# Slots filled by scattering rows instead of gathering them, and turned by transposing transfers

## The chip, the cores and the metric

The kernel runs on one core of one Trainium2 chip. Every time is a device time in microseconds (us) of that core; of several runs the median is given. The profile is of one further execution.

## The reference, cut to what matters

A layer on x of shape (2, 1024, 256), which is 2048 tokens (rows) of 256 numbers, or 16 row tiles of 128:

```python
xn = layernorm(x)
s  = groupnorm(tanh(relu(rope(xn @ W_Q)) + hh_b)) * weight + bias      # then the last two axes swapped
idx, w = route(xn, Wr, br)          # 32 experts in 8 groups; 4 groups kept, then the best 6 experts a token
moe = sum over the 6 chosen experts e of w[e] * (relu(xn @ W1[e].T)**2 @ W2[e].T)
g  = silu(relu(xn @ Ws1.T)**2 @ Ws2.T + moe)
out = x + s * g
```

Which experts a token goes to is known only on the chip.

## The kernel before, in words

Four chunks of four row tiles. Six row tiles (all of chunk 0, two of chunk 1) are *dense*: every expert is computed for them and multiplied by a gate, which is zero where the expert isn't chosen. The other ten (NR = 10) are *routed*: each of their tokens takes six *slots*, one for each chosen expert. The slots are sorted by expert and padded to whole tiles of 128, TILES = 91 of them, and each slot tile is multiplied by the weights of one expert only. All products are float16 in three parts (high by high, high by low, low by high).

The work is a list of 80 units k. The first eight (EARLY = 8) are the shared experts. Then come dense units, one expert for four row tiles (or two experts for two), and 23 *slot units* of up to four slot tiles. Every engine walks the same list, each unit's second product two or three units behind its first. The sequence on every engine is written by loops over k. A unit's steps are: TensorE first product (`first`); relu (VectorE for dense units, where it also multiplies the gate; ScalarE for slot units); ScalarE square and high part; low part `low` (VectorE from k = 13 on, GpSimd before); TensorE second product; for slot units a copy from PSUM to a ring `ysb` in SBUF (`leave_slots`, VectorE mostly, one in four ScalarE), one copy for two slot tiles.

The order of the 80 units before: 8 early, 12 dense (LEAD = 12), 23 slot units with 6 dense ones strewn between, 31 dense.

How rows reach slots before. SyncE stores the routed chunks of normalised x, 1 KB a row, to the HBM table `xtab` (`store_xtab`). VectorE has computed for each token its six slot numbers (`slot`, line 1350); from these one-hot matrices (lines 1302 to 1307) and products on TensorE (`place`, line 892) give for each slot the number of its token (`ids`). GpSimd then fetches each slot tile by an indirect transfer of 128 rows (line 607, 91 of them, ring of eight). TensorE turns the tile with four transposes (line 909) and ScalarE copies the turned tiles from PSUM to `xt` (line 703). Results go by plain stores of two slot tiles from `ysb` to `ytab` in slot order (line 471, SyncE). When all are stored GpSimd gathers, for each routed row tile and each of its six choices, 128 rows of `ytab` by `slot` (line 617, 60 of them), and VectorE adds each, scaled by its weight, to the row tile (`add`, line 1284), two in each unit from LAST + 5 on, LAST being the last slot unit. A row tile whose sum is whole goes through silu (ScalarE, line 733), two operations on VectorE (`finish`, lines 1292 and 1295) and a store. `END` is two steps after the last `finish`.

Weights arrive in 17 steps of two experts. Their low part is made by GpSimd for the first eight steps (line 550), by VectorE for the other nine (`low_w`, line 1171).

Of the kernel before, what the change touches and what calls it, by code (L numbers as in the profile page):

```python
# [53 lines left out]
POOL_STEPS = 8  # L54
SCALED = 1
XRING = 8
TRING = 8
HP = 2
HRING = 4
YRING = 6  # L60
KRING = 6
AHEAD = 5
OHRING = 4
GRING = 3
LEAD = 12
# [7 lines left out]
MAGIC = 0x5F3759DF  # L73
NEWTON = 3
# [4 lines left out]
def units():  # L79

    early = [("dense", BLOCKS[0], u) for u in range(NS)]
    early += [("shared", c, u) for c in ROUTED_CHUNKS for u in range(NS)]
    dense = [("dense", BLOCKS[0], u) for u in range(NS, N)]
    dense += [("dense", c, u) for c in BLOCKS[1:] for u in range(0, N, experts_in(c))]
    out, n = list(early), LEAD
    out += dense[:LEAD]
    for g in range(GROUPS):
        out.append(("slots", g, 0))  # L90
        if g * 3 // 10 != (g + 1) * 3 // 10 and g < GROUPS - 4:
            out.append(dense[n])
            n += 1
    return out + dense[n:], len(early)


def build(nc, x, wts, wr, br, wq, hh_b, gn, cos, sin, consts, out, xtab, ytab, gtab):
    with ExitStack() as ctx:
# [21 lines left out]
        yk = stage[:, 0:KRING * D].rearrange("p (n d) -> p n d", d=D)  # L120
        late = stage[:, KRING * D:WRING * WSTEP * WCOLS].rearrange("p (n t d) -> p n t d", t=2, d=D)
# [6 lines left out]
        cst = sb("cst", [P, 3 * P + NT + E])  # L128
        ident = cst[:, 0:P]
        iota = cst[:, 2 * P:3 * P]  # L130
        row_id = cst[:, 3 * P:3 * P + NT]
# [64 lines left out]
        fa = sb("fa", [P, NR, K], F16)  # L196
        fb = sb("fb", [P, NR, K], F16)
        ids = sb("ids", [P, P], I32)
# [5 lines left out]
        xgt = sb("xgt", [P, (XRING + TRING) * 2 * D], F16)  # L204
        xg = xgt[:, 0:XRING * 2 * D].rearrange("p (a h d) -> p a h d", h=2, d=D)
        xt = xgt[:, XRING * 2 * D:(XRING + TRING) * 2 * D].rearrange("p (a h r) -> p a h r", h=2 * KC, r=P)
        hots = xgt[:, 0:2 * OHRING * P * K].rearrange("p (w s r k) -> p w s r k", w=2, k=K, r=P)
        wq_sb = xgt[:, 2 * OHRING * P * K:2 * OHRING * P * K + 2 * KC * D].bitcast(F32).rearrange("p (k d) -> p k d", d=D)
        spare = xgt[:, 2 * OHRING * P * K + 2 * KC * D:2 * OHRING * P * K + 2 * KC * D + 2 * P].bitcast(F32)

        xb = xgt[:, :].bitcast(F32).rearrange("p (j d) -> p j d", d=D)
        one_a = hots[:, 0]
        one_b = hots[:, 1]
# [21 lines left out]
        xtab_stored = sem("xtab_stored")  # L235
        gt_stored = sem("gt_stored")
        g_landed = [sem(f"g_landed{s}") for s in range(GRING)]
        xg_landed = [sem(f"xg_landed{s}") for s in range(XRING)]
# [31 lines left out]
        ids_ready = sem("ids_ready")  # L270
# [4 lines left out]
        t_done = sem("t_done")  # L275
        xt_copied = sem("xt_copied")
# [57 lines left out]
        Q_AT = lambda p: EARLY + LEAD - 1 + 3 * p  # L334
# [8 lines left out]
        WK_AT = lambda i: EARLY + LEAD + 3 + i  # L343
        assert SM_AT(PAIRS - 1) < NU and ROOT_AT(0) + NEWTON - 1 <= VAR_AT(HALF)
# [4 lines left out]
        ADD_AT = LAST + 5  # L349
        adds_by = lambda k: max(0, min(NR * K, 2 * (k - ADD_AT + 1)))  # L350

        def sums_at(j):

            pair = j // (2 * J) * J + j % J
            if j in ROUTED:
                whole = ADD_AT + K * (ROUTED.index(j) + 1) // 2
# [21 lines left out]

        PLACED = EARLY + NR // 2

# [7 lines left out]
        low_by_dve = lambda k: k >= PLACED  # L388
# [26 lines left out]
        for k in range(NU + 2):  # L415
            if k + 1 in leaves and UNITS[k + 1][0] == "slots" and len(leaves[k + 1]) > 1:
                uses.append(("turn", k + 1, 1))
            uses += [("leave", i, 0) for i in leaving(k) if i != LAST]
            if k + 2 in leaves and UNITS[k + 2][0] == "slots":
                uses.append(("turn", k + 2, 0))  # L420
            uses += [("leave", i, h) for i in leaving(k) for h in range(i != LAST, len(leaves[i]))]
# [3 lines left out]
        def wait_bank(engine, *use):  # L425
# [5 lines left out]
            else:  # L431
                what, k, h = uses[n - 3]
                if what == "turn":
                    engine.wait_ge(xt_copied, leaves[k][h][-1] + 1)
                else:
                    wait_y(engine, store_no[k, h])
# [1029 lines left out]
```

## Time and profile before

| | us |
|---|---|
| median of 3 runs (lowest, highest) | 349.97 (348.16, 350.72) |
| the profiled execution | 350.93 |
| its span in the trace | 349.1 |
| TensorE busy | 296.2 (85%) |
| VectorE busy | 269.0 (77%) |
| ScalarE busy | 239.2 (69%) |
| GpSimd busy | 219.4 (63%) |

The span runs from the first to the last instruction; 1.8 us of the profiled execution lie around it. PE is TensorE's matmuls, PEld its weight loads, DVE VectorE, ACT ScalarE, POOL GpSimd, SP SyncE. Starts of rows are us from the span's start. A busy engine isn't always one that others wait for: that is read from the idle time before rows, which stands in square brackets with what ended it.

### The profile page before, as it was taken

Reading aid. Unit: us, or ns where it says so; the run is one execution under the profiler, and the core shown is the slowest. Engines: PE = TensorE matmul, PEld = TensorE weight load, DVE = VectorE, ACT = ScalarE, POOL = GpSimd, SP = SyncE. Lnnn points to the kernel's source line nnn. Section 1 sums busy time; section 2 is a strip of 40 time slices with the busy share of each in tenths; the row PEclk is TensorE's granted clock in tenths of the full one; section 3 lists DMA queues with packets and bytes.
Section 4 is the critical chain, followed back from the end, with each engine's and each line's share of the span. In section 5 each row is a group of like instructions: output and inputs, shape, how many; then the busy total and the mean of one; then the engine's idle time right before and its main releaser. Section 6 shows DMA issues by size and latency. Waiting matters only on the chain.

```text
span 349.1 us, 8188 instructions
## 1 busy us (share of the span) xinstructions
PE 296.2 (85%) x2716; PEld 232.2 (67%) x2716; DVE 269.0 (77%) x634; ACT 239.2 (69%) x383; POOL 219.4 (63%) x232
## 2 busy tenths in 40 slices
PE   0577796699999998879897999997897999899971
PEld 0344573466778887768787788885564778787861
DVE  3688889999896577657778876468837888889895
ACT  4878799945548978767788788895626754554541
POOL 1984788886587767455676757700157677765770
PEclk9997599989999999989999999999998999999997
DMA  7951125045478357465574747443787576767752
GB/s 250 410 198 60 65 81 197 7 147 155 135 240 283 122 171 248 128 217 152 159 225 150 246 145 240 160 153 126 225 282 254 164 204 182 201 187 204 206 142 86
DMA packets 38762, 62.89 MB, mean 180 GB/s; under 512 B 5026, under 2 KB 26690, under 8 KB 38722
## 3 DMA queue, kind: packets, MB, share of 16 engines
q1 hardware_dynamic: 31474, 42.57, 37.0%
q0 software_dynamic: 7248, 19.80, 20.0%
q8 instruction: 24, 0.39, 0.5%
q14 instruction: 16, 0.13, 0.1%
HBM read 46.66 MB, written 15.70 MB: 179 GB/s over the span
## 4 chain that ended last, share of the span: by engine, by line
PE 42%; DVE 24%; DVEq 10%; DMA 9%; issue 6%; ACT 5%; POOL 3%; ACTq 1%; POOLq 0%; SPq 0%
DMA wst<-ytab,slot 5%; PE hp L932 5%; DVE xs L1284 5%; PE rot L909 4%; DVEq L1286 4%; PE hp L934 3%; DVE hlo L1267 3%; PE dp L1001 3%; PE hp L933 3%; PE dp L1004 3%; PE dp L1003 2%; PE rot L960 2%; PE hp L945 2%; PE hp L947 2%; PE hp L946 2%
## 5 line engine op out<-in xcount | busy, mean ns | idle before, releaser
L607 POOL DMA_INDIRECT xgt<-xtab,ids x91 | 92.6, 1018 | 43.6 <-PE rot L909 25.5
L617 POOL DMA_INDIRECT wst<-ytab,slot x60 | 62.4, 1040 | 50.8 <-DMA ytab<-wst 24.1
L688 ACT ACTIVATE hf<-hf 128x512 f32<-128x512 f32 (+1 forms) x80 | 49.8, 623 | 64.2 <-DVE hf L1260 59.1
L1001 PE MATMUL dp<-wt,hhi 128*128 128x256 f16 x204 | 55.6, 273 | 3.4 <-DVE hlo L1267 2.0
L1004 PE MATMUL dp<-wt,hhi 128*128 128x256 f16 x204 | 55.6, 273 | 0.0
L1003 PE MATMUL dp<-wt,hlo 128*128 128x256 f16 x204 | 55.6, 273 | 0.0
L693 ACT ACTIVATE hhi<-hf 128x512 f16<-128x512 f32 (+1 forms) x80 | 49.9, 624 | 5.7
L945 PE MATMUL hp<-xh,wt 128*128 128x512 f16 (+1 forms) x148 | 51.2, 346 | 1.5 <-DVE hf L1260 1.5
L946 PE MATMUL hp<-xh,wt 128*128 128x512 f16 (+1 forms) x148 | 51.1, 345 | 0.0
L947 PE MATMUL hp<-xh,wt 128*128 128x512 f16 (+1 forms) x148 | 51.0, 345 | 0.0
L1267 DVE SCALAR_TENSOR_TENSOR hlo<-hf,hhi 128x512 f16<-128x512 f32 (+1 forms) x67 | 45.8, 683 | 3.7 <-ACT hhi L693 3.6
L1277 DVE COPY wst<-rot 128x512 f32<-128x512 f32 (+1 forms) x35 | 23.7, 679 | 31.5 <-PE rot L962 31.2
L703 ACT ACTIVATE xgt<-rot 128x1024 f16<-128x1024 f16 (+1 forms) x46 | 46.0, 1001 | 2.7 <-PE rot L909 1.7
L932 PE MATMUL hp<-xgt,wt 128*128 128x128 f16 x182 | 38.8, 227 | 2.3 <-issue 1.1
L934 PE MATMUL hp<-xgt,wt 128*128 128x128 f16 x182 | 38.8, 227 | 0.0
L1260 DVE SCALAR_TENSOR_TENSOR hf<-hp,gate_bc 128x512 f32<-128x512 f32 x48 | 32.9, 685 | 6.8 <-PE hp L947 5.2
L933 PE MATMUL hp<-xgt,wt 128*128 128x128 f16 x182 | 37.8, 221 | 0.0
L1284 DVE SCALAR_TENSOR_TENSOR xs<-wst,wk,xs 128x256 f32<-128x256 f32 x60 | 28.9, 481 | 7.8 <-DMA wst<-ytab,slot 4.7
L909 PE MATMUL rot<-id,xgt 128*128 128x128 f16 x364 | 28.1, 222 | 2.5 <-DVE wst L1277 2.2
L960 PE MATMUL rot<-wt,hhi 128*128 x91 | 25.0, 274 | 5.7 <-DVE hlo L1267 3.9
L1001 PEld LDWEIGHTS dp<-wt,hhi 128*128 128x128 f16 x204 | 22.1, 108 | 8.2 <-DVE hlo L1267 2.8
L909 PEld LDWEIGHTS rot<-id,xgt 128*128 128x128 f16 x364 | 23.9, 99 | 4.5 <-DVE wst L1277 2.8
(174 smaller groups left out, 696.2 us busy)
## 6 DMA issues: line engine op xcount, KB each, us to landing
gate_bc<-gtab SPq DMA_DIRECT2D x48, 256.0 KB, 4.1
ytab<-wst SPq DMA_DIRECT2D x45, 256.0 KB, 2.9
wst<-in_wts SPq DMA_DIRECT2D x17, 512.0 KB, 5.7
xs<-in_x SPq DMA_DIRECT2D x4, 512.0 KB, 4.8
xgt<-in_x SPq DMA_DIRECT2D x4, 512.0 KB, 6.4
out<-xgt SPq DMA_DIRECT2D x16, 128.0 KB, 3.7
xtab<-xn SPq DMA_DIRECT2D x3, 512.0 KB, 3.1
xgt<-xtab,ids POOLq DMA_INDIRECT x91, 3.4
```

What stands on the lines that cost most here:

```text
L607: nc.gpsimd.indirect_dma_start(xg[:, a % XRING, :, :].rearrange("p h d -> p (h d)"), None, xtab, bass.IndirectOffsetOnAxis(ids[:, a:a + 1] ...
L617: nc.gpsimd.indirect_dma_start(yk[:, n % KRING, :], None, ytab, bass.IndirectOffsetOnAxis(slot[:, n // K, n % K:n % K + 1], 0))\
L693: nc.scalar.activation(hhi[:, k % HRING, 0:width(k)], hf[:, k % HP, 0:width(k)], ACT.Copy)\
L909: mm = nc.tensor.transpose(turned(bank_of["turn", k, h])[:, q, half * KC + kc, :], xg[:, a % XRING, half, kc * P:(kc + 1) * P], id16[:, :])
L932: nc.tensor.matmul(o, hi, xt[:, a % TRING, kc, :], start=(kc == 0), stop=False)
L945: nc.tensor.matmul(o, hi, xhi, start=(kc == 0), stop=False)
L946: nc.tensor.matmul(o, hi, xlo, start=False, stop=False)
L947: mm = nc.tensor.matmul(o, lo, xhi, start=False, stop=(kc == KC - 1))
L1001: nc.tensor.matmul(o, hhi[:, k % HRING, hcols], hi, start=(e == 0 and q % 2 == 0), stop=False, skip_group_check=True)
L1003: nc.tensor.matmul(o, hlo[:, k % HRING, hcols], hi, start=False, stop=False, skip_group_check=True)
L1004: mm = nc.tensor.matmul(o, hhi[:, k % HRING, hcols], lo, start=False, stop=(e == N - 1), skip_group_check=True)
L1267: nc.vector.scalar_tensor_tensor(hlo[:, k % HRING, 0:width(k)], hf[:, k % HP, 0:width(k)], 1.0, hhi[:, k % HRING, 0:width(k)], ALU.mult, A ...
```

## The change

- GpSimd scatters x: for each routed row tile and choice, one indirect transfer writes its 128 rows of x to their slots in `xtab` (now in slot order, `place_x`), 60 in all. `xtab` is filled with zeros first, by 13 stores of 917 KB from a block of zeros that GpSimd writes at the start. The three stores `store_xtab` go.
- SyncE turns the slots' rows by 23 transposing transfers from `xtab` to `xt`, four slot tiles each (the last three), ring of four groups (`turn_slots`). Transposes on TensorE and the copies on ScalarE go, and the 91 gathers.
- GpSimd scatters each slot tile's results into `ytab`, which is now in token order with a token's six rows side by side (`place_y`, 91 of 128 rows each); padding slots write to spare rows. The plain stores `store_y` go. A row tile's six results come by one plain transfer of 786 KB from GpSimd (`load_results`, ten in all, ring of three) instead of six gathers.
- The one-hot matrices now carry a code of token and choice, for 91 slot tiles (six small operations a row tile instead of two of 768 columns), one row tile every second unit from k = 9 to 27, and `read_places` decodes the sums.
- LEAD is 27: 8 early units, 27 dense, 23 slot units in a row, 22 dense. Adds are four in a unit from LAST + 8 on; `finish` is on GpSimd. GpSimd makes low parts of weights for five steps and of units below k = 6 only; VectorE makes the rest, one weight step a unit. The root of the second gate block moves from GpSimd to VectorE. The result ring is 9 pairs instead of 6.

```diff
-POOL_STEPS = 8
+POOL_STEPS = 5
+POOL_LOWS = 6
-YRING = 6
+YRING = 9
+CLEAR = 7
-LEAD = 12
+LEAD = 27
+ADDS = 4
...
-        ADD_AT = LAST + 5
+        ADD_AT = LAST + 8
...
+            def turn_slots(g):
+                own = tiles_of(g)
+                if g == 0:
+                    sp.wait_ge(x_placed, 16 * NR * K)
+                    sp.wait_ge(place_ready, 1)
+                    sp.wait_ge(wqlo_ready, 1)
+                if g >= TRING:
+                    sp.wait_ge(l1_done, unit_at[("slots", g - TRING, 0)] + 1)
+                sp.dma_start_transpose(xt[:, g % TRING, :, 0:len(own) * P], xtab[own[0] * P:(own[-1] + 1) * P, :])\
+                  .then_inc(xt_landed[g % TRING], 16)
...
+            sp.wait_ge(zero_ready, 1)
+            own_rows = xtab.rearrange("(p n) w -> p (n w)", p=P)
+            for n in range(0, TILES, CLEAR):
+                sp.dma_start(own_rows[:, n * 2 * D:(n + CLEAR) * 2 * D], zeros).then_inc(x_cleared, 16)
...
+                if k == EARLY + LEAD - 2:
+                    for g in range(TRING - 1):
+                        turn_slots(g)
+                if k in leaves and UNITS[k][0] == "slots" and UNITS[k][1] + TRING - 1 < GROUPS:
+                    turn_slots(UNITS[k][1] + TRING - 1)
...
+            def place_x(i, k):
+                nc.gpsimd.indirect_dma_start(xtab, bass.IndirectOffsetOnAxis(slot[:, i, k:k + 1], 0),
+                                             xn16[:, ROUTED[i], :, :].rearrange("p h d -> p (h d)"), None)\
+                  .then_inc(x_placed, 16)
+            def place_y(v):
+                own = leaves[slot_exits[v][0]][slot_exits[v][1]]
+                wait_y(pool, v)
+                for q, a in enumerate(own):
+                    nc.gpsimd.indirect_dma_start(ytab, bass.IndirectOffsetOnAxis(place_of[:, a:a + 1], 0),
+                                                 ysb[:, v % YRING, q, :], None).then_inc(y_stored[v % YRING], 16)
+            def load_results(i):
+                if i >= KRING:
+                    pool.wait_ge(yk_used, K * (i - KRING + 1))
+                turn, first = i * P >> RBITS, i * P & (1 << RBITS) - 1
+                rows = ytab[0:PLACES, :].rearrange("(r m) d -> r m d", m=SPAN)[first:first + P, K * turn:K * (turn + 1), :]
+                nc.gpsimd.dma_start(yk[:, i % KRING, :, :], rows).then_inc(yk_landed[i % KRING], 16)
...
+            pool.wait_ge(slot_ready, 1)
+            pool.wait_ge(x_cleared, 16 * (TILES // CLEAR))
```

GpSimd, the whole of its transfers before, from the end of its other work (names as above; the last number of a row is how many such rows follow one another):

```order
L575 TENSOR_TENSOR hlo<-hf,hhi 128x512 [waits hi_done] x4
L607 DMA xgt<-xtab,ids 128x512 [waits xtab_stored,ids_ready]
L607 DMA xgt<-xtab,ids 128x512 x7
L607 DMA xgt<-xtab,ids 128x512 [waits t_done] x83
L617 DMA wst<-ytab,slot 128x256 [waits y_stored4,y_stored3,y_stored5,y_stored2,wlo_dve,y_stored1,y_stored0]
```

The same place now:

```order
L584 TENSOR_TENSOR hlo<-hf,hhi 128x512 [waits hi_done]
L612 DMA xtab<-xn,slot 11648x512 [waits x_cleared,slot_ready,xlo_ready]
L612 DMA xtab<-xn,slot 11648x512 x59
L621 DMA ytab<-wst,place_of 28672x256 [waits y_out,place_ready]
L621 DMA ytab<-wst,place_of 28672x256
...
L630 DMA wst<-ytab 128x1536 [waits y_stored5,y_stored4,y_stored6,y_stored3,y_stored7,y_stored2,y_stored8,y_stored1,y_stored0]
L630 DMA wst<-ytab 128x1536 x2
L630 DMA wst<-ytab 128x1536 [waits yk_used] x2
```

The 60 transfers by `slot` stand now ahead of the slot phase, and the 91 by slot tile wait for results instead of preceding them.

SyncE now, around the start of the slot units (`gate_bc` is the broadcast gate row of a dense unit):

```order
L478 DMA gate_bc<-gtab 128x512 [waits relu_dve] x5
L470 DMA_TRANSPOSE xgt<-xtab 128x4x512 [waits wqlo_ready,place_ready,x_placed]
L470 DMA_TRANSPOSE xgt<-xtab 128x4x512 x2
L478 DMA gate_bc<-gtab 128x512 [waits relu_dve]
L470 DMA_TRANSPOSE xgt<-xtab 128x4x512
L470 DMA_TRANSPOSE xgt<-xtab 128x4x512 [waits l1_done] x18
```

The first transposing transfer waits for all 60 scatters; one gate row stands behind the first three.

## Rows read from the trace of the kernel before

**Rows 1.** The page: busy time, and the groups of GpSimd's transfers.
```profile
PE 296.2 (85%) x2716; PEld 232.2 (67%) x2716; DVE 269.0 (77%) x634; ACT 239.2 (69%) x383; POOL 219.4 (63%) x232
L607 POOL DMA_INDIRECT xgt<-xtab,ids x91 | 92.6, 1018 | 43.6 <-PE rot L909 25.5
L617 POOL DMA_INDIRECT wst<-ytab,slot x60 | 62.4, 1040 | 50.8 <-DMA ytab<-wst 24.1
L703 ACT ACTIVATE xgt<-rot 128x1024 f16<-128x1024 f16 (+1 forms) x46 | 46.0, 1001 | 2.7 <-PE rot L909 1.7
L909 PE MATMUL rot<-id,xgt 128*128 128x128 f16 x364 | 28.1, 222 | 2.5 <-DVE wst L1277 2.2
```

**Rows 2.** Timeline of POOL: start, length, what, [idle before and its end].
```profile
91.48 1.65 POOL L607 DMA_INDIRECT xgt<-xtab,ids  x1 [0.18 <-issue]
105.99 0.94 POOL L607 DMA_INDIRECT xgt<-xtab,ids  x1 [0.97 <-PE rot L909]
134.37 0.95 POOL L607 DMA_INDIRECT xgt<-xtab,ids  x1 [0.30 <-issue]
135.62 0.95 POOL L607 DMA_INDIRECT xgt<-xtab,ids  x1 [0.30 <-issue]
226.58 0.95 POOL L607 DMA_INDIRECT xgt<-xtab,ids  x1 [0.30 <-issue]
251.66 1.31 POOL L617 DMA_INDIRECT wst<-ytab,slot  x1 [24.13 <-DMA ytab<-wst]
```

**Rows 3.** Timeline of DVE: slot numbers, one-hots, weight steps.
```profile
58.65 0.19 DVE L1350 TENSOR_SCALAR slot<-top_s 128x60 int32<-128x60 f32 x1
60.82 0.87 DVE L1361 TENSOR_SCALAR eoff<-eoff 1x128 int32<-1x128 int32 x1
92.57 2.35 DVE L1171 SCALAR_TENSOR_TENSOR wt<-wst,wt 128x1024 f16<-128x1024 f32 x2
```

**Rows 4.** Busy time, granted clock, DMA share and GB/s in two stretches.
```profile
8.00:18.00 10.00, 4.37 (x48) 2.98 (x48) 7.00 (x30) 8.94 (x20) 8.59 (x9) 1.00 1.03 401
144.00:227.00 83.00, 76.61 (x861) 65.49 (x860) 57.93 (x116) 66.02 (x98) 53.65 (x55) 0.98 0.58 181
```

**Rows 5.** DMA issues: what, count, KB each, us from issue to landing.
```profile
xs<-in_x SPq DMA_DIRECT2D x4, 512.0 KB, 4.8
xgt<-xtab,ids POOLq DMA_INDIRECT x91, 3.4
wst<-ytab,slot POOLq DMA_INDIRECT x60, 4.2
```

**Rows 6.** Timeline of PE: first product and first second product of a slot unit; transposes between.
```profile
111.07 0.23 PE L932 MATMUL hp<-xgt,wt 128*128 128x128 f16 x1
114.41 1.05 PE L909 MATMUL rot<-id,xgt 128*128 128x128 f16 x16
118.24 1.17 PE L909 MATMUL rot<-id,xgt 128*128 128x128 f16 x16
122.85 0.27 PE L960 MATMUL rot<-wt,hhi 128*128 x1
```

**Rows 7.** Timeline of DVE: first copy of slot results; units with two adds.
```profile
123.70 0.69 DVE L1277 COPY wst<-rot 128x512 f32<-128x512 f32 x1 [3.14 <-PE rot L962]
261.40 0.68 DVE L1267 SCALAR_TENSOR_TENSOR hlo<-hf,hhi 128x512 f16<-128x512 f32 x1
262.00 1.07 DVE L1284 SCALAR_TENSOR_TENSOR xs<-wst,wk,xs 128x256 f32<-128x256 f32 x2
263.26 0.69 DVE L1260 SCALAR_TENSOR_TENSOR hf<-hp,gate_bc 128x512 f32<-128x512 f32 x1 [0.20 <-PE hp L947]
265.73 0.69 DVE L1260 SCALAR_TENSOR_TENSOR hf<-hp,gate_bc 128x512 f32<-128x512 f32 x1 [0.20 <-issue]
339.80 0.76 DVE L1267 SCALAR_TENSOR_TENSOR hlo<-hf,hhi 128x512 f16<-128x512 f32 x1
```

**Rows 8.** The chain of waits, piece by piece, from the last slot result on.
```profile
246.29 4.46 DMA ytab<-wst
251.66 7.84 DMA wst<-ytab,slot
```

**Rows 9.** Groups by line: placing products, old one-hots, GpSimd and VectorE on 128x256.
```profile
L892 PE MATMUL bp<-xgt 128*128 128x128 f16 x60 | 11.6, 352 | 2.6 <-DVE xgt L1307 2.4
L1304 DVE TENSOR_TENSOR xgt<-iota,fb 128x768 f16<-128x768 f16 x10 | 9.8, 984 | 0.0
L539 POOL TENSOR_TENSOR xn<-xn 128x256 f16<-128x256 f32 x16 | 10.7, 686 | 5.0 <-ACT xn L639 4.5
```

More of the change, by code:

```diff
@@ L90, in units @@
         out.append(("slots", g, 0))
[L91 to L94, printed above, removed]
+    return out + dense[LEAD:], len(early)
 def build(nc, x, wts, wr, br, wq, hh_b, gn, cos, sin, consts, out, xtab, ytab, gtab):
@@ L415, in build @@
         for k in range(NU + 2):
[L416 to L421, printed above, removed]
+            uses += [(i, h) for i in leaving(k) for h in range(len(leaves[i]))]
         use_no = {use: n for n, use in enumerate(uses)}
@@ L431, in wait_bank @@
             else:
[L432 to L436, printed above, removed]
+                wait_y(engine, store_no[uses[n - 3]])
         @block.sync
@@ L506, in _ @@
                 load_gate(n)
-            load_w(8)
-            load_w(9)
+            for s in range(8, WRING + POOL_STEPS):
+                load_w(s)
             f = 0
@@ new lines, in _ @@
+            pool.wait_ge(xlo_ready, NT)
+            pool.wait_ge(slot_ready, 1)
+            pool.wait_ge(x_cleared, 16 * (TILES // CLEAR))
+            for i in range(NR):
+                for k in range(K):
+                    place_x(i, k)
+            pool.wait_ge(place_ready, 1)
+            for v in range(len(slot_exits)):
+                place_y(v)
+            for s in range(YRING):
+                pool.wait_ge(y_stored[s], 16 * sum(len(leaves[k][h]) for k, h in slot_exits[s::YRING]))
@@ L624, in _ @@
+            for i in range(KRING):
+                load_results(i)
+            for k in range(LAST, END):
+                for i in range(adds_by(k - 1) // K, adds_by(k) // K):
+                    if i + KRING < NR:
+                        load_results(i + KRING)
+                for j in FINISH:
+                    if max(finish_at[j] + 1, LAST) == k:
+                        finish(j)
         @block.scalar
@@ L774, in _ @@
             for k in range(EARLY, END):
-                if k + 1 < NU and UNITS[k + 1][0] == "slots" and len(leaves[k + 1]) > 1:
-                    copy_slots(k + 1, 1)
                 if k < NU:
@@ L1011, in queries @@
                     pe.wait_ge(wqlo_ready, 1)
+                    pe.wait_ge(place_ready, 1)
                 else:
@@ L1057, in _ @@
                     experts()
[L1058 to L1060 removed]
+                place([i for i in range(NR) if HOT_AT(i) + 1 == k])
+                if k == GATES_AT + 1:
                     for b in range(1, len(BLOCKS)):
                         turn_gates(b)
[L1063 to L1064 removed]
                 if 2 <= k < NU:
```

288 lines of the change are left out of this document (134 added, 154 removed).

## The prediction

> **What bounds the kernel now.** The page's first line [rows 1] has TensorE busy 85% of the span, and it is not what the change leaves as the limit. I read the groups of transfers next: GpSimd issues 91 gathers of slot rows and 60 of results [rows 1]. Its timeline shows at what rate: with nothing to wait for, a transfer is 0.95 us of work and 0.30 us of issue, one each 1.25 us (134.37 and 135.62 [rows 2]). In the slot phase 55 of them are 53.65 us of work [rows 4], 0.975 each, so 1.28 us with the issue; that is the rate I use. While VectorE makes weight low parts two at a time [rows 3] the first eight gathers take from 91.48 to 105.99, 14.5 us less 0.67 of real waiting, about 1.7 each [rows 2]. From the first gather on GpSimd is busy to 227.5, but its 91 gathers alone need only 116 of those 136 us; of the 43.6 us in which it stood idle before them 25.5 were ended by TensorE's transposes [rows 1], which free its ring. So before, GpSimd follows TensorE; then the last store of results lands and the first gather of results needs 4.46 and 7.84 us in the chain [rows 8]. In the tail a dense unit with two adds takes 2.47 us (263.26 to 265.73 [rows 7]).
>
> **What goes.** 364 transposes, 28.1 us of TensorE, and 46 copies, 46.0 us of ScalarE [rows 1]. They lie in the slot phase, where TensorE is busy 76.61 of 83 us [rows 4]. Counted by themselves the transposes would be worth up to 28 us. Whether they are depends on what is late next.
>
> **What is late next is GpSimd.** The change gives it 60 + 91 indirect transfers that now stand one behind another around the slot phase: x first, then the slot units, then results. I price a scatter like a gather, since each is 128 rows of 1 KB by one index a row; the nearest rows below and above are 0.95 + 0.30 and the 1.65 and 1.31 of the first after a pause [rows 2] with 0.30 each. I take 1.28 and keep 1.0 and 1.6 for the range. The chain, step by step:
>
> 1. Slot numbers are written at 58.65 + 0.19 = 58.8 [rows 3]; nothing ahead of them changes but GpSimd's block of zeros.
> 2. 60 scatters of x. Up to about 94 VectorE has one weight step a unit of 3.1 us, where before it had two in 3.5; by that share the excess of 0.42 us becomes 0.24, so 23 scatters at 1.52 are 35 us. The other 37 at 1.28 are 47.4. Last one out at 141.2, landed at 143.7 (3.4 from issue [rows 5], less the 0.95 already counted).
> 3. The first transposing transfer of 512 KB. No row shows one. A plain one of the same size takes 4.8 us to land [rows 5]; I take that, 148.5. TensorE can be there earlier: VectorE is through its offsets at 61.7 [rows 3], then come two weight steps at 1.2, a low part and the query weights, so the first relu of unit 8 is at about 66. Nine units at 3.1 (relu 0.60 and low part 0.60 by their distance in rows 7, weight step 1.18 [rows 3], half of a one-hot of some 1.45: one operation like that of line 1304 in rows 9, which is 0.98, and six of 91 columns at the 0.19 or less of rows 3, partly overlapped) reach 94; twelve of 2.47 [rows 7] plus half of a 1.16 us placing of tokens [rows 9] are 36.6, and six of 2.47 are 14.8. That is 145. So the slot phase starts at **148.5**, set by the scatters, and TensorE waits some 4 us for it.
> 4. From the first product of slots to the end of the first copy out was 111.07 to 124.39, 13.3 us [rows 6, 7]. The 2.2 us of transposes in it [rows 6] go: 11.1. First scatter of results at 159.6.
> 5. 91 scatters at 1.28 are 116.5, to 276.1. A slot unit is four of them, 5.1 us. TensorE needs less: a first product of slots with a dense second product behind it was 3.3 us (111.07 to 114.41 [rows 6]), and the second product of slots is no longer than the dense one. The ring of nine pairs lets TensorE run 18 tiles ahead, so it leaves the slot phase 20 us earlier and waits for the results with dense units; VectorE reaches its first adds some 15 us before they can begin, and PE, ACT and DVE stand idle.
> 6. Last scatter landed at 278.6 (2.5 as above; the last store took 4.46 [rows 8]). The first load of results is 786 KB instead of 128: from a gather's 4.2 [rows 5] and 655 KB more at some 250 GB/s, 6.8; the 7.84 of rows 8 had other traffic beside it. First add at 285.4.
> 7. 60 adds, four a unit. Two are 1.07 with their wait to the next operation 1.26 [rows 7], so four are 2.3 with it, and a unit is 0.60 + 0.60 + 2.33 = 3.53. The first 2.3, fourteen units 49.4, the last low part 0.7: 337.8.
> 8. From the end of that operation to the end of the span was 340.56 to 349.1, 8.5 us [rows 7]. `finish` is now two GpSimd operations of 0.69 [rows 9] and no longer queues behind adds; no change. **346.3**.
>
> With the 1.8 us around the span this is 348.1, against 350.93 of the profiled execution by its own measure and 349.97 as the median. I forecast **348**.
>
> So the 25 us of transposes and copies come back as about 4 us of waiting for x, 15 us of waiting for results, and adds twice as dense in fewer units (3.53 us against 2.47).
>
> **What I cost at nothing.** The 13 stores of zeros are 11.9 MB. DMA is full with loads to about 20 us at 401 GB/s [rows 4]; at that rate zeros take 30 us and end at 50, before the slot numbers; at 300 GB/s at 60, a microsecond late. The cover is the empty DMA between 20 and 58 us; weight steps 6 and 7 queue behind them and are wanted at about 60. The zero block itself is 3584 columns on GpSimd before 6.4 us; a GpSimd operation of 256 columns is 0.69 [rows 9], by which it would be 9.6 us and 4 us late, but that one reads two operands and this one none. Padding slots' writes ride on the same transfers.
>
> **Rivals.**
>
> A. *Transposing transfers are slow and become the bound* (slower). SyncE issues 23 of them, one at a time on its queue. From the point where one takes over 5.1 us, GpSimd's time for four tiles, they set the slot phase. At 6 us each the last lands at 143.7 + 138 = 281.7, results are all out some 10 us later, then 9.3 + 52.4 + 8.5: 363.7 with what lies around. At 8 us it is 410. For it: 512 KB in rows of 1 KB, scattered results at 100 GB/s beside it, and no row that shows a transpose. Against: a 512 KB load lands in 4.8 us latency included [rows 5], and three are ahead of their use. Chance 0.17.
> The Trainium skill, "VectorE: DVE Perf Modes", section "The three transpose paths", puts a crossbar transpose of one 128x128 block at 1309 ns against 390 on TensorE and sends work that may end in PSUM to TensorE: taken per block, sixteen to a transfer, that would be an estimate of 20.9 us each and a kernel of over 700 us. The same skill's "DMA: Bandwidth & Descriptors", "Latency and other measured facts", has 261 GB/s for such transfers, which would be 2.0 us each as an estimate and leave my sum as it is. No row here decides between them.
>
> B. *Scatters are cheaper than gathers, or don't suffer from VectorE* (faster). At 1.0 us each, x is placed by 126 and TensorE sets the start at 145; results are out at 156.1 + 91 = 247.1, the first add at 256.4, and 52.4 + 8.5 + 1.8 give 319. With a rate of 1.25 everywhere and nothing lost to VectorE it is 336. Against: 151 gathers in the trace and only few under 1.25. Chance of an end under 340: 0.17.
>
> C. *Scatters are dearer*, 1.5 us on average: 10 us later for x, 20 for results: 378. For it: rows that begin after a pause take 1.3 to 1.65 [rows 2], and writes to HBM may be slower than reads. Chance 0.08.
>
> D. *Zeros are late*. If HBM takes stores at 180 GB/s they end at 86; x, weight steps and gates stand behind them, 27 us: 375. Chance 0.06.
>
> The forecast has 0.52, with a range of its own of 340 to 356: within it the load of results (4.2 to 7.8), the transposing transfer's landing (3 to 8), scatter rate 1.25 to 1.32.
>
> **Range and chances.** From 332 to 376: below lies a part of B (0.08), above a part of A (0.07), C and D (0.05). Changes under 1% can't be told from none here: faster is under 346.5, slower over 353.5. Of the forecast's 0.52, 0.23 is under, 0.20 within, 0.09 over. Faster 0.23 + 0.17 = 0.40, same 0.20, slower 0.09 + 0.31 = 0.40.
>
> **What would show it.** Step 2: GpSimd's 60 scatters without idle from about 59 to 141, the first transposing transfer right behind. Step 3: TensorE idle a few us before its first slot product near 148. Step 5: results scattered at 1.28 us without idle to about 276; copies out waiting for the ring. Steps 6 and 7: one long idle of VectorE of some 15 us ended by the first load of results, then units of 3.5 us. A shows itself by slot products waiting for transposing transfers at an even distance of more than 5.1 us; D by GpSimd's first scatter later than 60. The forecast is wrong at once if a scatter's row is far from 0.95 us.

## The result, and the profile after

| | before | changed |
|---|---|---|
| median of ten runs, us | 349.74 | **412.6** (410.0 to 416.4) |
| ratio to before | | **1.179** (95%: 1.174 to 1.184) |
| span of the profiled execution, us | 349.1 | 409.3 |

The change makes the kernel 18% slower. The forecast was 348 us with a range to 376, so it missed by 64.6 us. The page, as in [rows 1]: busy time, then groups (busy, mean ns | idle before, what ended it), then DMA issues (KB each, us to landing).

```profile
PE 291.7 (71%) x2352; PEld 212.4 (52%) x2352; DVE 270.6 (66%) x666; ACT 204.8 (50%) x334; POOL 229.3 (56%) x249
L621 POOL DMA_INDIRECT ytab<-wst,place_of x91 | 92.0, 1011 | 75.5 <-DVE wst L1286 48.4
L612 POOL DMA_INDIRECT xtab<-xn,slot x60 | 64.1, 1069 | 19.3 <-issue 19.3
L639 POOL TENSOR_TENSOR xgt<-xs,xgt 128x256 f32<-128x256 f32 x16 | 11.8, 740 | 36.1 <-issue 35.3
xtab<-xgt SPq DMA_DIRECT2D x13, 896.0 KB, 21.6
wst<-ytab POOLq DMA_DIRECT2D x10, 768.0 KB, 6.3
```

No engine is busy for as large a share of the span as before. The scatters cost what was forecast: 1.01 to 1.07 us and 0.30 of issue. The chain of the prediction can be laid beside the trace, step by step. First the milestones of GpSimd and VectorE (start, length, what, [idle before]):

```profile
67.67 1.25 POOL L612 DMA_INDIRECT xtab<-xn,slot  x1 [1.29 <-issue]
148.81 0.96 POOL L612 DMA_INDIRECT xtab<-xn,slot  x1 [0.30 <-issue]
197.90 0.96 POOL L621 DMA_INDIRECT ytab<-wst,place_of  x1 [48.13 <-DVE wst L1286]
316.33 0.96 POOL L621 DMA_INDIRECT ytab<-wst,place_of  x1 [0.30 <-issue]
```
```profile
66.55 0.19 DVE L1386 TENSOR_SCALAR slot<-top_s 128x60 int32<-128x60 f32 x1
325.64 2.23 DVE L1295 SCALAR_TENSOR_TENSOR xs<-wst,wk,xs 128x256 f32<-128x256 f32 x4 [8.59 <-DMA wst<-ytab]
```

| milestone, us | forecast | measured | late by |
|---|---|---|---|
| slot numbers | 58.8 | 66.7 | 7.9 |
| last x scatter issued | 141.2 | 149.8 | 8.6 |
| TensorE through the lead | 145 | 181.5 | 36.5 |
| first product of slots | 148.5 | 184.1 | 35.6 |
| first scatter of results | 159.6 | 197.9 | 38.3 |
| last scatter of results issued | 276.1 | 317.3 | 41.2 |
| first add | 285.4 | 325.6 | 40.2 |
| end of the span | 346.3 | 409.3 | 63.0 |

So there are three jumps: 7.9 us before the slot numbers, 28 more in the lead of dense units, and 22.8 in the tail, where first add to end is 83.7 us, not 60.9. Between them the scatters of results took 119.4 us instead of 116.5.

**The lead.** GpSimd stood idle 48.13 us, because TensorE came late. The waits from 67 to 184 us (engine, line, what it waited for: us, times, longest):

```profile
DVE hf L1269 <- PE hp L959: 37.2, 23, 3.3
PE bp L915 <- DVE xgt L1310: 25.6, 10, 3.4
```

TensorE waits for VectorE ten times, VectorE for TensorE 23 times. One turn of it, on TensorE and then on VectorE:

```profile
114.40 0.27 PE L1016 MATMUL dp<-wt,hhi 128*128 128x256 f16 x1
117.77 0.66 PE L915 MATMUL bp<-xgt 128*128 128x91 f16 x6 [3.10 <-DVE xgt L1310]
118.22 0.63 PE L957 MATMUL hp<-xh,wt 128*128 128x512 f16 x1
118.65 0.63 PE L958 MATMUL hp<-xh,wt 128*128 128x512 f16 x1
```
```profile
113.40 0.69 DVE L1269 SCALAR_TENSOR_TENSOR hf<-hp,gate_bc 128x512 f32<-128x512 f32 x1 [0.24 <-PE hp L959]
114.00 0.68 DVE L1276 SCALAR_TENSOR_TENSOR hlo<-hf,hhi 128x512 f16<-128x512 f32 x1
114.60 1.22 DVE L1180 SCALAR_TENSOR_TENSOR wt<-wst,wt 128x1024 f16<-128x1024 f32 x1
115.74 0.55 DVE L1307 TENSOR_TENSOR xgt<-iota,fb 128x768 f16<-128x768 f16 x1
116.21 1.50 DVE L1310 TENSOR_SCALAR xgt<-cst,fa 128x91 f16<-128x91 f32 x6
121.03 0.69 DVE L1269 SCALAR_TENSOR_TENSOR hf<-hp,gate_bc 128x512 f32<-128x512 f32 x1 [3.31 <-PE hp L959]
```

In every second unit VectorE makes a tile's one-hots last, behind the unit's relu, low part and weight step. TensorE wants them first in its next unit. The relu needs this unit's first product, the next first product stands behind the one-hots: neither engine can run ahead, and the two relus of such a pair came at 113.40 and 121.03. TensorE pays twice: the products behind the wait stand 0.43 us apart at L957, where shortly before, at 112.12 and 112.33, they stood 0.21 apart. The granted clock says the same: 0.90 on average from 67 to 184 us, a mixture of 2.4 and 1.2 GHz.

**The tail.** GpSimd's `finish` is a product, a drain and an add. On GpSimd's timeline (a row without brackets followed its forerunner directly):

```profile
349.07 0.74 POOL L636 TENSOR_TENSOR xs<-tz,xn 128x256 f32<-128x256 f32 x1
354.94 0.72 POOL L639 TENSOR_TENSOR xgt<-xs,xgt 128x256 f32<-128x256 f32 x1 [5.12 <-issue]
355.60 0.57 POOL L630 DMA_DIRECT2D wst<-ytab  x1
356.18 0.75 POOL L636 TENSOR_TENSOR xs<-tz,xn 128x256 f32<-128x256 f32 x1
362.32 0.72 POOL L639 TENSOR_TENSOR xgt<-xs,xgt 128x256 f32<-128x256 f32 x1 [5.39 <-issue]
363.00 0.72 POOL L636 TENSOR_TENSOR xs<-tz,xn 128x256 f32<-128x256 f32 x1
363.88 0.72 POOL L639 TENSOR_TENSOR xgt<-xs,xgt 128x256 f32<-128x256 f32 x1 [0.15 <-issue]
```

There are 16 such pairs. In five of them a load of results (L630) was issued just ahead, and the add comes 5.1 to 5.5 us after the product; in ten it comes 0.15 after. The profile calls the gap "issue": it shows nothing that was waited for. But in all five the add begins 0.17 to 0.18 us after that load has landed: the one issued at 355.60, for example, took 6.5 us to land, so it landed at 362.1, and the add began at 362.32. The first pair of all is another matter. The load ahead of it (issued at 336.97, 4.5 to land) had landed 4.8 us before the add began; experiment 3 comes back to it:

```profile
337.52 0.75 POOL L636 TENSOR_TENSOR xs<-tz,xn 128x256 f32<-128x256 f32 x1
346.28 0.72 POOL L639 TENSOR_TENSOR xgt<-xs,xgt 128x256 f32<-128x256 f32 x1 [8.02 <-issue]
```

ScalarE's next silu waits for that add, its squares queue behind the silu, and VectorE's low parts wait for them:

```profile
347.09 0.42 ACT L762 ACTIVATE tz<-xs 128x256 f32<-128x256 f32 x1 [7.25 <-POOL xgt L639]
347.42 0.61 ACT L727 ACTIVATE hf<-hf 128x512 f32<-128x512 f32 x1
```

**The start.** ScalarE's copies of turned x, at L684, are two to a row:

```profile
11.00 4.72 ACT L684 ACTIVATE xh<-rot 128x1024 f16<-128x1024 f16 x2 [0.34 <-PE rot L852]
19.71 4.71 ACT L684 ACTIVATE xh<-rot 128x1024 f16<-128x1024 f16 x2
```

Eight of them took 18.8 us of busy time, against 7.9 before; one by itself takes 2.48 us (median), against 1.02. The list of the change leaves this out: the scatters send whole tiles to the table by slot number, so a tile's row must be the token that the slot number belongs to. The first load of x was therefore altered too, to four neighbouring tokens on a partition, and the copy that puts the columns back in the order of tokens now writes every fourth element.

### The profile page after: what moved, and what is told of

It reads as the page before. It is cut to its first block, busy times and chain, and to the rows that moved or that the text cites. A ratio compares the mean times of both kernels' runs of the same rounds, so it can differ in the third digit from the quotient of the medians.

```text
span 409.3 us, 7342 instructions
## 1 busy us (share of the span) xinstructions
PE 291.7 (71%) x2352; PEld 212.4 (52%) x2352; DVE 270.6 (66%) x666; ACT 204.8 (50%) x334; POOL 229.3 (56%) x249
## 4 chain that ended last, share of the span: by engine, by line
POOL 25%; issue 19%; PE 8%; DMA 4%; DVE 3%; POOLq 2%; ACT 1%; DVEq 0%; ACTq 0%; SPq 0%
POOL ytab L621 22%; POOL xgt L639 2%; POOLq L637 2%; DMA ytab<-wst,place_of 2%; DMA xgt<-xtab 1%; DMA wst<-ytab 1%; PE dp L1015 1%; PE dp L1013 1%; PE dp L1016 1%; PE hp L959 1%; POOL xs L636 1%; PE hp L958 1%; PE hp L957 1%; DVE xgt L1310 1%; ACT tz L762 1%
## 5 line engine op out<-in xcount | busy, mean ns | idle before, releaser
L621 POOL DMA_INDIRECT ytab<-wst,place_of x91 | 92.0, 1011 | 75.5 <-DVE wst L1286 48.4
L612 POOL DMA_INDIRECT xtab<-xn,slot x60 | 64.1, 1069 | 19.3 <-issue 19.3
L1013 PE MATMUL dp<-wt,hhi 128*128 128x256 f16 x204 | 60.4, 296 | 8.2 <-DVE hlo L1276 8.1
L1276 DVE SCALAR_TENSOR_TENSOR hlo<-hf,hhi 128x512 f16<-128x512 f32 x74 | 54.5, 736 | 15.4 <-ACT hhi L732 15.3
L1015 PE MATMUL dp<-wt,hlo 128*128 128x256 f16 x204 | 59.9, 294 | 0.0
L1016 PE MATMUL dp<-wt,hhi 128*128 128x256 f16 x204 | 59.7, 293 | 0.0
L957 PE MATMUL hp<-xh,wt 128*128 128x512 f16 (+1 forms) x148 | 55.9, 378 | 1.0 <-DVE hf L1269 1.0
L959 PE MATMUL hp<-xh,wt 128*128 128x512 f16 (+1 forms) x148 | 56.1, 379 | 0.0
L958 PE MATMUL hp<-xh,wt 128*128 128x512 f16 (+1 forms) x148 | 56.1, 379 | 0.0
L1295 DVE SCALAR_TENSOR_TENSOR xs<-wst,wk,xs 128x256 f32<-128x256 f32 x60 | 33.4, 556 | 12.9 <-DMA wst<-ytab 8.6
L639 POOL TENSOR_TENSOR xgt<-xs,xgt 128x256 f32<-128x256 f32 x16 | 11.8, 740 | 36.1 <-issue 35.3
L1015 PEld LDWEIGHTS dp<-wt,hlo 128*128 128x128 f16 x204 | 23.5, 115 | 6.4 <-issue 1.9
L1047 PE MATMUL bp<-cst,xn 128*128 128x128 f32 x32 | 6.8, 353 | 26.3 <-ACT xn L831 21.1
```

Source lines behind the costliest of these rows:

```text
L612: nc.gpsimd.indirect_dma_start(xtab, bass.IndirectOffsetOnAxis(slot[:, i, k:k + 1], 0), xn16[:, ROUTED[i], :, :].rearrange("p h d -> p (h ...
L621: nc.gpsimd.indirect_dma_start(ytab, bass.IndirectOffsetOnAxis(place_of[:, a:a + 1], 0), ysb[:, v % YRING, q, :], None).then_inc(y_stored[ ...
L957: nc.tensor.matmul(o, hi, xhi, start=(kc == 0), stop=False)
L958: nc.tensor.matmul(o, hi, xlo, start=False, stop=False)
L959: mm = nc.tensor.matmul(o, lo, xhi, start=False, stop=(kc == KC - 1))
L1013: nc.tensor.matmul(o, hhi[:, k % HRING, hcols], hi, start=(e == 0 and q % 2 == 0), stop=False, skip_group_check=True)
```

## The experiments

Twelve kernels. An edit is given against the changed kernel unless another is named; edits are cut to the lines that matter. Times are medians, ratios are to the kernel before.

**1. Copies in one run, reads changed instead.**
```diff
-by_quad = ... "p h k (c r jj) -> p h k c r jj"
+by_quad = ... "p h k (c jj r) -> p h k c r jj"
-own = by_quad(xh)[:, :, :, c, :, 2 * (i % 2):2 * (i % 2) + 2].rearrange("p h k r t -> p t (h k) r")
+own = xh[:, :, :, 2 * i * P:2 * (i + 1) * P].rearrange("p h k (t r) -> p t (h k) r", t=2)
```


> The turned x is copied to xh in runs of 128 elements, as before the change, and only the view that the dense units, the shared units and the router read it by is changed to match (the queries then read x's columns in another order, so the branch part of the output is left wrong; its work is the same). Theory: the late slot numbers (66.74 instead of 58.84) come from ScalarE's copy, 2.35 us instead of 1.02, eight times: each copy takes about 1.0 again, slot numbers stand at 58 to 60, the first dense unit's relu near 66, and all that follows moves up with them: about 401 us (398 to 404). Rival: the zero stores and the late weights hold the early part: copies at 1.0 us, but slot numbers within 1 us of 66.7, and the time within 3 us of 412.6.

538.12 us, ratio 1.536 (1.527 to 1.546), which neither theory had. The copies did take 1.02, but slot numbers came only at 70.89. The price moved to TensorE, which now reads neighbouring columns of its moving operand 256 bytes apart:

```profile
L959 PE MATMUL hp<-xh,wt 128*128 128x512 f16 x76 | 79.4, 1045 | 0.0
```

443 ns was the mean of that group in the changed kernel, and 0.87 us between two products (113.08 to 113.95) stands against 0.43 at 118.22, in stretches at 1.2 GHz both (256-column products stand 0.21 apart in this kernel just before). The experiment changed what is written and what is read, so it doesn't settle the question; number 5 repeats it with the writing alone.

**2. One-hot products one unit later.**
```diff
-place([i for i in range(NR) if HOT_AT(i) + 1 == k])
+place([i for i in range(NR) if HOT_AT(i) + 2 == k])
```


> TensorE's products with the one-hots of a tile are put one unit later in its program (two units after the unit in which VectorE makes them, instead of one). Theory: in the lead of 27 dense units TensorE and VectorE take turns, since the one-hots stand behind the relu of the same unit and ahead of the next unit's first product: the waits of about 3 us at L915 and at the relu go, a pair of units takes 6 to 7 us instead of 9 to 10, TensorE has its first slot product at 153 to 157 (set by the last x scatter, landed near 152, and a turn), 27 to 31 us earlier than 183.9, and the time is 382 to 386 us. Rival one: TensorE's own rate is the bound there (strided reads of xh, or a low clock): waits at L915 go, but pairs stay over 8.5 us, first slot product after 172, time over 398. Rival two: GpSimd's x scatters slow VectorE: the same, with VectorE's operations longer than 0.69, 0.68 and 1.22 us.

391.73 us, ratio 1.118 (1.110 to 1.125), 20.9 us less than the changed kernel. The waits at L915 fell from 25.6 to 5.2 us, relus of the lead run from 71.81 to 147.67, 2.92 us a unit, and TensorE was through it at 149. From 67 to 150 us the clock is 1.00. But the first product of slots did not come at 153 to 157:

```profile
158.17 0.96 POOL L612 DMA_INDIRECT xtab<-xn,slot  x1 [0.30 <-issue]
179.19 0.96 POOL L621 DMA_INDIRECT ytab<-wst,place_of  x1 [20.05 <-DVE wst L1286]
```
```profile
165.52 0.29 PE L944 MATMUL hp<-xgt,wt 128*128 128x128 f16 x1 [16.57 <-DMA xgt<-xtab]
```

The theory holds for the turn-taking, and neither rival does: VectorE's operations kept their lengths. Its size was 6 to 10 us too large, since the x scatters came out 9.4 us later than in the changed kernel. GpSimd's timeline shows where, and experiment 6 tests it:

```profile
82.37 2.50 POOL L612 DMA_INDIRECT xtab<-xn,slot  x1 [0.31 <-issue]
85.18 0.96 POOL L612 DMA_INDIRECT xtab<-xn,slot  x1 [0.30 <-issue]
86.44 2.18 POOL L612 DMA_INDIRECT xtab<-xn,slot  x1 [0.30 <-issue]
88.93 2.49 POOL L612 DMA_INDIRECT xtab<-xn,slot  x1 [0.30 <-issue]
```
```profile
82.35 1.21 DVE L1180 SCALAR_TENSOR_TENSOR wt<-wst,wt 128x1024 f16<-128x1024 f32 x1
86.58 1.21 DVE L1180 SCALAR_TENSOR_TENSOR wt<-wst,wt 128x1024 f16<-128x1024 f32 x1
88.91 1.21 DVE L1180 SCALAR_TENSOR_TENSOR wt<-wst,wt 128x1024 f16<-128x1024 f32 x1
```

**3. Loads of results issued by SyncE.**
```diff
-nc.gpsimd.dma_start(yk[:, i % KRING, :, :], rows).then_inc(yk_landed[i % KRING], 16)
+sp.dma_start(yk[:, i % KRING, :, :], rows).then_inc(yk_landed[i % KRING], 16)
```
(with their waits, called in SyncE's unit ADD_AT - 1 and after)

> The ten loads of slot results are issued by SyncE instead of GpSimd; finish stays on GpSimd with the same operations. Theory: in finish the drain between GpSimd's product and its add waits until the load that the same engine issued ahead of it has landed, 5.0 to 8.0 us in eight of the 16 rows: without loads on its queue the gap is 0.2 us each time, the group at L639 shows under 5 us of idle instead of 36.1, ScalarE's 33.0 us of waiting for it go, and the stretch from first add to end falls from 83.7 to 61 to 66 us: 390 to 395 us. Rival: the add waits for x loaded again, or for transfers at large: gaps stay at 5 us and more, and the time stays within 4 us of 412.6.

397.95 us, ratio 1.140 (1.132 to 1.147), 14.7 us less, and 3 us above the range of the theory. The five gaps behind loads are gone (the expectation speaks of eight; it was six with the first pair). In 15 of the 16 pairs product and add now stand 0.14 apart:

```profile
348.05 0.74 POOL L644 TENSOR_TENSOR xs<-tz,xn 128x256 f32<-128x256 f32 x1 [2.09 <-ACT tz L763]
348.93 0.73 POOL L647 TENSOR_TENSOR xgt<-xs,xgt 128x256 f32<-128x256 f32 x1
```

ScalarE's waits for `finish` went from 33.0 to 2.2 us. With the landing times above this shows that the drain on GpSimd waits for the load that GpSimd issued. The gap of the first pair stays:

```profile
331.40 0.73 POOL L644 TENSOR_TENSOR xs<-tz,xn 128x256 f32<-128x256 f32 x1 [13.78 <-ACT tz L763]
339.73 0.74 POOL L647 TENSOR_TENSOR xgt<-xs,xgt 128x256 f32<-128x256 f32 x1 [7.60 <-ACT xn L832]
```

The profile puts it down to a row of the branch, but it is 7.60 us in each of the six kernels whose loads SyncE issues, whatever else they changed, so it isn't that; what it waits for stays open. The edit also takes away a second hold-up, which no run separates from the drain: GpSimd had to wait for a free buffer before it issued a load (8.81 and 5.03 us, with `finish` behind it in its order), so that its first product came at 337.52 and now comes at 331.40. The tail is 71.7 us (324.20 to 395.9), still 6 over what was expected: see 7.

**4. All three edits of 1 to 3.**


> All three edits of the three kernels before it in one (contiguous copies with the queries' columns in another order, the one-hot products one unit later, the loads issued by SyncE). If the three causes are separate and are all that stands between forecast and result: slot numbers at 58 to 60, last x scatter landed at 143 to 145, slot phase from 147 to 150, y scatters done near 277, end of the span near 346 to 350, time 348 to 352 us, the same as the kernel before. If another cause is left (scatters slower beside denser work, or a later bound that the three hid): over 358.

515.08 us, ratio 1.471 (1.462 to 1.480). TensorE's doubled reads of experiment 1 hide everything else, so this one says nothing on the sum. Number 8 takes its place.

**5. Copies in one run, reads left as they are.**
```diff
-own = by_quad(xh)[:, :, :, c, :, 2 * (i % 2):2 * (i % 2) + 2].rearrange("p h k r t -> p t (h k) r")
+own = xh[:, :, :, 2 * i * P:2 * (i + 1) * P].rearrange("p h k (t r) -> p t (h k) r", t=2)
```


> As the changed kernel, but ScalarE writes xh in runs of 128 elements (the address pattern of the kernel before), while TensorE still reads four neighbouring columns as one token of each tile: x's columns are then in the wrong order and the results wrong, the work and every other pattern the same. Theory: the copies take about 1.0 us each instead of 2.35, slot numbers stand at 58 to 60.5 instead of 66.7, and the rest follows by the same 6 to 8 us: about 405 us (402 to 408). Rival: the zero stores (21.6 us from issue to landing) and the weights behind them hold the early part: slot numbers within 1.5 us of 66.7, time 411 to 414.

404.28 us, ratio 1.156 (1.149 to 1.163), 8.3 us less. Two rows are enough:

```profile
58.46 0.20 DVE L1386 TENSOR_SCALAR slot<-top_s 128x60 int32<-128x60 f32 x1
```
```profile
11.10 1.02 ACT L684 ACTIVATE xh<-rot 128x1024 f16<-128x1024 f16 x1 [0.35 <-PE rot L852]
```

That is within 0.2 us of the kernel before, which had them at 58.65 [rows 3]. The strided copies are the whole of the late start; the zeros, which stayed, cost it nothing.

**6. Weight splits beside the scatters** (against experiment 2).
```diff
-nc.vector.scalar_tensor_tensor(wt[:, s * WSTEP:(s + 1) * WSTEP, 1, :], wst[:, s % WRING, :, :], W_SCALE,
-                               wt[:, s * WSTEP:(s + 1) * WSTEP, 0, :], ALU.mult, ALU.subtract)
+nc.vector.scalar_tensor_tensor(wt[:, s * WSTEP:(s + 1) * WSTEP, 1, 0:8], wst[:, s % WRING, :, 0:8], W_SCALE,
+                               wt[:, s * WSTEP:(s + 1) * WSTEP, 0, 0:8], ALU.mult, ALU.subtract)
```
(and a second scaled copy of the same weights in ScalarE's `high_w`)

> As the kernel with the one-hot products one unit later (391.7 us), but VectorE's 12 splits of weights (128x1024, 1.2 us each, L1180) are cut to 8 columns each, and ScalarE writes a second copy of the high half in their place; the low half of those weights is thus left out of the computation. In the kernel with later products eleven of the 60 x scatters took 2.0 to 2.65 us, each beside such a split, the mean was 1.221 and not 1.069, and the last was issued at 158.17, not at 148.81. Theory: VectorE's split holds up GpSimd's scatter: without it no scatter over 1.7 us, mean 1.00 to 1.10, the last issued at 149 to 152, time 382 to 387 us. Rival: transfers of weights and gates, which stay, hold the scatters up: mean over 1.17, last issued after 156, time over 388.

380.65 us, ratio 1.090 (1.084 to 1.096), 11.1 us less than experiment 2. The mean fell to 1019 ns, the longest to 1.44 us, and the last x scatter was issued at 146.00:

```profile
L612 POOL DMA_INDIRECT xtab<-xn,slot x60 | 61.2, 1019 | 19.2 <-issue 19.2
```

A little better than expected. VectorE's splits hold up GpSimd's scatters, and the weights' transfers, which stayed, don't. The Trainium skill, "SBUF — State Buffer", section "SBUF: two separate sides", says that VectorE and GpSimd share one pair of ports under an exclusive lock, and that a transfer issued by GpSimd can be starved in this way. The trace agrees as to the split: a scatter that begins at its start (82.37 against 82.35) takes 2.50 us and not 0.96, and its excess, 1.54, is close to the split and the f16 comparison behind it (1.14 and 0.47 by their distance in the lead). Where a relu follows the split instead, the scatter beside it (86.44, the split at 86.58) takes 2.18, and its excess, 1.22, is the split's own 1.21. No run took the relus and low parts apart.

**7. `finish` back on VectorE**, GpSimd keeping the loads.
```diff
-nc.gpsimd.tensor_tensor(acc[:, j, :], tz[:, FINISH.index(j) % 2, :], sm[:, j, :], ALU.mult)
+nc.vector.tensor_tensor(acc[:, j, :], tz[:, f % 2, :], sm[:, j, :], ALU.mult)
```
(both operations and the drain between them, called after the unit's adds)

> finish is moved back from GpSimd to VectorE, as before the change; GpSimd keeps the loads of slot results. Theory (the drain behind a load is the wait): ScalarE's 33.0 us of waiting for finish go, as with the loads on SyncE, and no GpSimd operation runs beside the adds, so that an add takes 0.48 to 0.50 us instead of 0.556; against that VectorE has 32 operations of some 0.4 us more. The stretch from first add to end is 68 to 76 us instead of 83.7, the time 397 to 405. Rival: finish waits for ScalarE's silu or for x loaded again, wherever it runs: the same waits on VectorE, time over 408.

402.38 us, ratio 1.152 (1.145 to 1.159): as the theory had it. ScalarE no longer waits for `finish` at all, the tail is 73.3 us (327.91 to 401.2), and:

```profile
L1283 DVE SCALAR_TENSOR_TENSOR xs<-wst,wk,xs 128x256 f32<-128x256 f32 x60 | 29.0, 483 | 12.6 <-DMA wst<-ytab 8.3
```

An add takes 483 ns here, 556 in the changed kernel and 567 in experiment 3, where the longest took 955 (here 487): GpSimd's products and adds run beside VectorE's adds and slow them. That is 60 times 0.08, at most 5 us. Against that VectorE has the 16 adds of `finish`, 6.8 us, and as many products.

**8. Three causes taken away at once:** the edits of 5, 2 and 3.


> Three edits in one: ScalarE writes xh in runs of 128 elements (x's columns are then in the wrong order, the work the same), one-hot products one unit later, loads issued by SyncE. If the causes are separate, the three gains of 8.3, 20.9 and 14.7 us add up: 412.6 - 43.9 = 368.7 us (366 to 371), which leaves 21 us between the forecast of 348 and a kernel with none of the three. If one hides behind another: over 373.

369.55 us, ratio 1.061 (1.056 to 1.065), 43.1 us less: the three gains add up within a microsecond. Experiments 2 and 3 by themselves had been put together first:

> One-hot products one unit later and the loads issued by SyncE, both in one kernel; all of the computation is done. If the two causes are separate, their gains of 20.9 and 14.7 us add up: 412.6 - 20.9 - 14.7 = 377.0 us (374 to 380). If the second only filled idle time that the first had made: over 383.

376.31 us, ratio 1.077 (1.072 to 1.081): additive too.

**9. The weight splits as well:** the edits of 8 and 6.


> The three edits of the kernel of this call that has three, and in the fourth place the weight splits of VectorE cut to 8 columns with a second copy by ScalarE instead (the low half of 24 experts' weights is left out; x's columns in the wrong order). Without the splits the scatters were 11.1 us quicker to the end; if that adds too: 368.7 - 11.1 = 357.6 us (355 to 361). What is left to 348 would stand in the tail (first add to end about 70 us instead of 60.9). If the splits' hold on the scatters was worth less where units start earlier: over 362.

361.48 us, ratio 1.037 (1.034 to 1.040). It is 8.1 us less than 8, not 11.1, and lies between the ranges of the two theories. The x scatters themselves still gained 9.6 us (last one begun at 148.59 and 139.02). Some of it was lost behind them: the last scatter needed 4.6 us to land here, and the first transposing transfer went out right behind it, at 143.68; in 8 it went out at 151.00, 2.4 us after that scatter's start. So the first product of slots is 6.9 us earlier (148.79 and 155.71). TensorE is now second by little: it waits 3.8 us for that transfer, and 15.1 in 8.

**10. Plain transfers for the transposing ones.**
```diff
-sp.dma_start_transpose(xt[:, g % TRING, :, 0:len(own) * P], xtab[own[0] * P:(own[-1] + 1) * P, :])
+sp.dma_start(xgt[:, at:at + len(own) * 2 * D].rearrange("p (a w) -> p a w", w=2 * D),
+             xtab[own[0] * P:(own[-1] + 1) * P, :].rearrange("(a p) w -> p a w", p=P))
```


> As the changed kernel, with each of the 23 transposing transfers replaced by a plain one of the same bytes (x's rows are left unturned, so the products of the slot phase are wrong). Theory: the transposing transfers are hidden but for the first, whose landing of 5.17 us stands in the chain, and whose issue takes SyncE some 2.3 us: 2 to 5 us less, 407.5 to 411 us. Rival (slow transposing transfers, my rival A): the scatters or TensorE are held up by them over the whole slot phase: y scatters go from 119 to under 116 us, time under 405.

413.18 us, ratio 1.187 (1.181 to 1.193): no different from the changed kernel. A plain transfer landed in 4.3 us (median), the first transposing one of the changed kernel in 5.17. But from the issue of the first one to the first product of slots it is 5.3 us in both kernels (178.76 to 184.06, and 181.10 to 186.43), and TensorE waits 2.6 us for it in both. So the small gain I expected isn't there, and rival A falls entirely.

```profile
178.76 5.17 DMA xgt<-xtab
```

**11. A longer lead** (against the kernel with 2 and 3, all of the computation done): `LEAD = 31` for 27.


> As the kernel with later products and SyncE's loads (376.3 us), all of the computation done, with a lead of 31 dense units instead of 27. TensorE waited 15.2 us there for the first transposing transfer, and four more dense units of 2.5 us fit into that; they leave the tail, where each costs VectorE a relu and a low part of 0.6 us each beside four adds. Theory: nothing moves before the first slot product, the tail is about 5 us shorter: 371 us (369 to 374). Rival: the number of units after the slots doesn't set the tail, but the adds' own chain (silu, finish, loads) does: 375 to 378.

370.59 us, ratio 1.064 (1.060 to 1.067), 5.7 us less, and from first add (305.32) to end 63.0 us instead of 70.5. This is the fastest complete version of the new design that I ran. It does not beat the kernel before, and nor does number 9, which leaves work out.

## Why the prediction was wrong

**Step 1, wrong by 7.9 us.** "Nothing ahead of them changes but GpSimd's block of zeros" was false. The change rewrites ScalarE's copy with an element step, and I had priced neither the step nor the copy. Experiment 5 gives it back to 0.2 us. The excess on ScalarE is 18.8 - 7.9 = 10.9 us for eight copies; 7.9 us of delay reach the slot numbers. What I cost at nothing beside it, the zeros, did cost nothing: the last landed at 49.4, and I had 50.

**Step 2, right, with two errors inside.** 60 scatters took 82.1 us from first to last end, forecast 82.4. But that is at a lead that runs slowly. At the pace that I had forecast for it (experiment 2), VectorE is never idle, its splits meet more scatters, and they take 91.2. My excess of 0.24 a scatter was too small by 9 us, and the error of step 3 hid it.

**Step 3, the failed step, 28 us more.** The rates were right: with the waits gone a unit takes 2.92 us, forecast (9 x 3.1 + 12 x 3.05 + 6 x 2.47) / 27 = 2.94. The order was not read. I added half of a one-hot and half of a placing to each unit as if the engines could overlap them; but the products wait for one-hots that stand last in the unit ahead, and so the engines take turns. Experiment 2 moves ten groups of six small products by one unit and takes away 32.5 us of TensorE's lateness at the end of the lead (181.5 to 149), of which 18.7 reach the first scatter of results and 20.9 the end. The rest goes into step 2's hidden error. The lower clock (0.90 instead of 1.00) is part of the same loss, since it follows each wait.

**The transposing transfer, right.** Assumed 4.8, landed in 5.17, and hidden afterwards (TensorE waits 2.6 us for such transfers in all). Of the two estimates beside rival A, 20.9 us a transfer is refuted and 2.0 too short.

**Step 4, 2.7 us too low:** 13.8 instead of 11.1 us. From the first product to the end of the first copy out it is still 13.1 us, before 13.3, so taking 2.2 us of transposes out of it gave back almost nothing; 0.8 more pass from the copy to the scatter. **Step 5, right in kind, 2.9 us too low:** 1.31 a scatter against 1.28, without idle, copies out waiting for the ring. **Step 6, right in sum,** 8.4 from the last scatter's end to the first add, forecast 9.3, but with luck: two errors go against each other. The first load was issued 3.7 us after that scatter's end, where I had 2.5, and landed in 4.7, where I had 6.8 by a rate of 250 GB/s that no row shows. VectorE's one long idle before the adds was 8.6 us, not some 15.

**Steps 7 and 8, wrong by 22.8 us.** "`finish` is now two GpSimd operations of 0.69 and no longer queues behind adds; no change" counted the operations and not the drain between them. With a load just issued on the same engine that drain waits until the load has landed, 5.1 to 5.5 us five times. With the loads on another engine 12 us come back (83.7 to 71.7), a part of them because GpSimd no longer waits for a free buffer ahead of `finish`. 10 to 11 us remain: units with adds stand 4.19 us apart on average in experiment 3 (324.20 to 382.79, 14 units) where I had 3.53. At most 5 of it are adds slowed by `finish` (experiment 7). The rest is not settled; 1.4 of it lie behind the last adds (385.30 to 395.9, forecast 9.2), and the constant gap of 7.60 us in the first `finish` may have a part in it.

**The sum closes.** 412.6 less copies 8.3, turn-taking 20.9 and drain 14.7, each measured alone, is 368.7, and 369.6 was measured; the splits take off another 8.1. Against the forecast the span of experiment 9 is 12.9 us long (359.2 and 346.3): +2.3 to the first scatter of results (161.9), +2.5 in the 91 scatters (161.89 to 280.90), -2.7 to the first add, +10.9 in the tail.

**Rivals.** A, C and D are refuted: transposing transfers are hidden, a scatter costs what a gather did, zeros were in time. B too: a scatter's rate was 1.31, and not 1.0. (Its second case, 1.25 everywhere, gives 342 us by the prediction's own terms, not 336.) None of the four had the two mechanisms that decided, a new mutual wait of two engines and a drain that waits for a transfer, nor the strided copy. Even without them the forecast was no gain: GpSimd's 151 indirect transfers in a row, with a turnaround in the middle, bound the kernel where TensorE did before.

## What to carry to other kernels

When a change moves a small producer and its consumer, write down for both engines what stands ahead of each in their orders: if the consumer stands before the work that the producer's forerunner waits for, no rate matters, the engines take turns. On GpSimd count drains as well as operations, and ask for each what transfer the engine has just issued. Price every access pattern that a changed layout turns from runs into steps, on the side that writes and on the side that reads.

## What the runs showed of the hardware

- A drain on GpSimd between two dependent operations held the second back until a load of 786 KB that GpSimd had issued just ahead had landed: the gap was 5.1 to 5.5 us, and the second operation began 0.17 to 0.18 us after the landing, five times of five. Without such a load it was 0.15. The first such pair of every run has a gap of its own, 7.60 us without a load of GpSimd's and 8.02 with one in the changed kernel, whose cause is open.
- ScalarE's copy of 1024 columns from PSUM to f16 took 1.02 us in runs of 128 elements and 2.48 with a step of four elements (8 bytes). The Trainium skill, "SBUF — State Buffer", section "Door 1: The DMA port swizzle", gives eight two-byte elements as the step that is still free. The measurement decides: this write was not free at four.
- TensorE's reads of a 512-column moving operand whose neighbouring columns lie 256 bytes apart cost twice the time of a run (0.87 and 0.43 us apart, both at 1.2 GHz).
- An indirect scatter of 128 rows of 1 KB costs GpSimd 0.96 us and 0.30 of issue, as the gather did. Beside VectorE's 128x1024 splits it took up to 2.65.
- The first transposing transfer of 512 KB landed in 5.17 us, a plain one of the same bytes in 4.3 (median); issuing a transposing one took SyncE 1.5 to 3.8 us, a plain one 0.4 to 0.6.
